# A vision block on eight cores: the gates' norm row spread by DMA through DRAM, and two pauses in the weight loads

**Trace summary.** One profiled execution on the slowest core, in us unless ns is written; L12 is line 12 of the kernel. 1 busy time (PEld: TensorE's weight loads), 2 busy tenths in 40 slices (PEclk: granted clock), 3 DMA queues, 4 the chain that ended last, 5 costly groups with the idle time before them and its releaser, 6 DMA issues.

```text
span 94.0 us, 2145 instructions; the slowest of 8 cores (93.2 to 94.0 us)
## 1 busy us (share of the span) xinstructions
PE 87.6 (93%) x774; PEld 77.8 (83%) x774; DVE 65.6 (70%) x184; ACT 64.5 (69%) x140; POOL 23.3 (25%) x29
## 2 busy tenths in 40 slices
PE   6998999999988999999999999999999999999960
PEld 2175558766867699999999999999999999999940
DVE  1318942899778450566899999999999983364270
ACT  5400035878998799899989899999856776448100
POOL 1300001037796807999800050000000000000000
PEclk9999999999999999999999999999999999999999
DMA  1979989752777687689877860000000000000011
GB/s 21 152 190 256 257 248 343 213 155 66 151 237 232 171 274 181 173 238 266 180 260 176 254 188 0 0 7 0 0 3 0 0 0 0 7 0 0 0 66 66
DMA packets 8257, 11.83 MB, mean 126 GB/s; under 512 B 1384, under 2 KB 3896, under 8 KB 8248
## 3 DMA queue, kind: packets, MB, share of 16 engines
q1 hardware_dynamic: 8104, 11.65, 45.4%
q10 hardware_dynamic: 144, 0.05, 0.2%
HBM read 11.39 MB, written 0.31 MB: 124 GB/s over the span
## 4 chain that ended last, share of the span: by engine, by line
PE 80%; DVE 7%; DMA 6%; SPq 3%; issue 2%
PE ps L657 29%; PE ps L429 29%; DMA xl_raw<-xl 6%; PE ps L614 3%; PE ps L492 3%; PE ps L463 3%; PE ps L530 2%; PE ps L435 1%; SPq L376 1%; SPq L373 1%; PE ps L449 1%; PE ps L585 1%; PE ps L698 1%; PE ps L603 1%; PE ps L442 1%
## 5 line engine op out<-in xcount | busy, mean ns | idle before, releaser
L840 ACT ACTIVATE gel<-u,b_sb 128x304 f32<-128x304 f32 x32 | 17.5, 547 | 8.3 <-DVE u L1058 8.3
L1058 DVE TENSOR_TENSOR u<-ps,r_bc 128x304 f32<-128x304 f32 x32 | 14.9, 469 | 8.0 <-PE ps L657 5.2
L657 PE MATMUL ps<-x_hi,w_hi 128*128 128x304 f32 x64 | 19.7, 309 | 0.1
L429 PE MATMUL ps<-g_hi,w_hi 128*128 128x304 f32 x64 | 19.4, 303 | 0.0
L429 PE MATMUL ps<-g_lo,w_hi 128*128 128x304 f32 x64 | 19.4, 303 | 0.0
L429 PE MATMUL ps<-g_hi,w_lo 128*128 128x304 f32 x64 | 19.3, 302 | 0.0
L657 PE MATMUL ps<-x_hi,w_lo 128*128 128x304 f32 x64 | 19.3, 302 | 0.0
L727 ACT ACTIVATE w_hi<-w_raw 128x512 fp32r<-128x512 f32 x32 | 18.9, 619 | 0.0
L657 PE MATMUL ps<-x_lo,w_hi 128*128 128x304 f32 x64 | 18.9, 303 | 0.0
L1139 DVE TENSOR_TENSOR g_lo<-gel,g_hi 128x304 fp32r<-128x304 f32 x32 | 16.3, 508 | 2.7 <-ACT g_hi L844 2.7
L844 ACT ACTIVATE g_hi<-u,b_sb 128x304 fp32r<-128x304 f32 x32 | 17.2, 537 | 0.0
(11 more groups left out here) (123 smaller groups left out, 107.4 us busy)
## 6 DMA issues: line engine op xcount, KB each, us to landing
w_raw<-w_pieces SPq DMA_DIRECT2D x36, 256.0 KB, 3.6
xl_raw<-xl SPq DMA_DIRECT2D x6, 144.0 KB, 5.4
xl_raw<-xl SPq DMA_DIRECT2D x6, 128.0 KB, 5.2
out<-out_sb SPq DMA_DIRECT2D x2, 152.0 KB, 1.8
con_sb<-consts SPq DMA_DIRECT2D x1, 115.0 KB, 7.4
head_rows<-head_of SPq DMA_DIRECT2D x1, 80.0 KB
vec_sb<-vecs ACTq DMA_DIRECT2D x1, 53.0 KB, 3.1
gate_sb<-gate_w SPq DMA_DIRECT2D x1, 8.0 KB
```

The lines of the kernel that those rows point to most:

```text
L429: mm = pe.matmul(dst, a, b, start=(first and n == 0), stop=(last and n == 2))
L657: mm = pe.matmul(ps[:, HID_BANKS[m % HBUF], 0:TOK], w, x[:, k, :], start=(start and n == parts[0]), stop=(stop and n == parts[-1]))
L840: act.activation(gel[:, m % GBUF, :], u[:, m % UBUF, :], ACT.Gelu, bias=b1_sb[:, m:m + 1]).then_inc(gelu_ok, 1)
L1058: dve.tensor_tensor(u[:, m % UBUF, :], ps[:, HID_BANKS[m % HBUF], 0:TOK], r_bc[:, :], ALU.mult).then_inc(u_ok, 1)
```

**Old kernel.**

| | us |
|---|---|
| time, median of 3 runs (lowest to highest) | 96.07 (95.66 to 96.19) |
| the profiled execution, its own time | 96.09 |
| span of the slowest core in it (all cores 93.2 to 94.0) | 94.0 |
| PE busy | 87.6 (93%) |
| DVE busy | 65.6 (70%) |
| ACT busy | 64.5 (69%) |
| POOL busy | 23.3 (25%) |
| granted TensorE clock, mean by core | 0.995 to 1.000 |
| chain that ended last: PE / DVE / DMA | 80% / 7% / 6% |

**Task.**

```python
def reference(x, ...):                       # x: 64 images, 3 x 96 x 96
    h = tok(x, W_lin, b_lin, class_token, position_embeddings)      # 36 patches of 768 pixels -> 256, + class token
    h = concatenate([cls_tok, h], axis=1)                           # 64 x 38 x 256
    h = h + attn(layernorm(h), w_qkv, w_proj, b_proj, w_dwc, b_dwc) # linear attention, 16 heads of 16, 3-tap convolution
    h = h + ffn(layernorm(h), gate_w, gate_b, rms_w, w1, b1, w2, b2)
    return h

def ffn(x, ...):                             # E = 8 experts, D = 256, H = 512
    logits = xf @ gate_w.T + gate_b
    ms = mean(logits * logits, axis=-1)
    logits = logits * rsqrt(ms + eps) * rms_w
    gates = softmax(logits / 0.5, axis=-1)
    g = top_1(gates)
    norm_g = g / (g + 1e-06)                 # one number per token
    h = gelu(einsum('nd,edh->neh', xf, w1) + b1)
    y = einsum('neh,ehd->ned', h, w2) + b2
    return (y * norm_g[:, None, None]).sum(axis=1)
```

**Patch.** The six matmuls that spread `gate_n` at piece 28 (three products, each of them two matmuls in the profile) and ScalarE's copy of their result go. In their place the SyncE queue, once the last weights are issued, stores `gate_n` to a row of 304 numbers in DRAM in two transfers, waits for both, and loads that row to all 128 partitions of `row_bc` in a third; the final VectorE operations wait for this one. Apart from that the queue's wait before transfer 5 is now for the second `kv_product` in place of the first, and a new wait before transfer 7 is for the second `spread_inverses`.

```diff
--- before.py
+++ after.py
@@ -77,7 +77,7 @@
 
 LOADS = [1] * MT
 IN_FLIGHT = 3
-PAUSE_AT = 5
+PAUSE_KV, PAUSE_Z = 5, 7
 ROWS_AFTER = 1
 ALL_ROWS = 4 * 16
 LAG = 5
@@ -96,7 +96,6 @@
 LO_LATE = 4
 RESIDUAL_AT = (8, 10)
 FIRST_HIDDEN = 4
-GATE_AT = MT - 4
 GROUPS = 4
 GATE_STEPS = 14
 
@@ -179,6 +178,7 @@
         hc2 = sb("hc2", [128, KT, TOK])
         h2 = sb("h2", [128, KT, TOK])
         row_bc = sb("row_bc", [128, TOK])
+        n_home = nc.dram_tensor("n_home", (TOK,), F32).ap()
         r_bc = sb("r_bc", [128, TOK])
         out_sb = sb("out_sb", [128, KT, TOK])
 
@@ -228,7 +228,6 @@
         ps_var2 = ps[0:TT, 1, 0:NT]
         ps_r = ps[:, 1, 0:TOK]
         ps_logit = ps[0:TT, 4, 0:NT * EXPERTS].rearrange("p (t n) -> p t n", t=NT)
-        ps_n = ps[:, 1, 0:TOK]
         by_image = lambda ap: ap.rearrange("p (i s) -> p i s", i=IMG)
 
         toks = [slice(SEQ * i, SEQ * i + TT) for i in TILE0]
@@ -325,7 +324,7 @@
         gate_v = sem("gate_v")
         gate_rms = sem("gate_rms")
         gate_t = sem("gate_t")
-        n_ps = sem("n_ps")
+        n_out = sem("n_out")
         n_ok = sem("n_ok")
 
         hid_ps = sem("hid_ps")
@@ -363,6 +362,12 @@
             n = (TI - SKIP[t]) * SEQ
             found = ps[:, O_BANKS[t][k], 0:n].rearrange("p (i s) -> p i s", s=SEQ)
             return found, conv[:, k, own_cols(t)].rearrange("p (i s) -> p i s", s=SEQ)
+
+        def home_parts(value, home):
+
+            own, skip = own_cols(NT - 1), SKIP[NT - 1] * SEQ
+            yield home[0:own.start].rearrange("(t p) -> p t", p=TT), value[:, 0:NT - 1]
+            yield home[own].rearrange("(t p) -> p t", t=1), value[skip:TT, NT - 1:NT]
 
         block = ctx.enter_context(nc.Block())
 
@@ -397,8 +402,10 @@
             for i, n in enumerate(LOADS):
                 if i >= IN_FLIGHT:
                     sp.wait_ge(ld_w[i - IN_FLIGHT], 16)
-                if i == PAUSE_AT:
-                    sp.wait_ge(kvp_ps, 1)
+                if i == PAUSE_KV:
+                    sp.wait_ge(kvp_ps, 2)
+                if i == PAUSE_Z:
+                    sp.wait_ge(z_ps, 2)
                 sp.dma_start(w_raw[:, first:first + n, :], w_pieces[:, first:first + n, :]).then_inc(ld_w[i], 16)
                 first += n
                 if i == ROWS_AFTER:
@@ -406,6 +413,11 @@
                     sp.dma_start(row_sb[:, :], rows).then_inc(ld_rows, 16)
                     sp.dma_start(head_rows[:, :], head_of).then_inc(ld_rows, 16)
                     sp.dma_start(b1_sb[:, :], b1).then_inc(ld_rows, 16)
+            sp.wait_ge(gate_v, NT + GATE_STEPS)
+            for there, here in home_parts(gate_n, n_home):
+                sp.dma_start(there, here, allow_slow_non_contiguous=True).then_inc(n_out, 16)
+            sp.wait_ge(n_out, 16 * 2)
+            sp.dma_start(row_bc[:, :], n_home.partition_broadcast(128)).then_inc(n_ok, 16)
             for k in range(KT):
                 sp.wait_ge(out_ok, k + 1)
                 sp.dma_start(out[:, k, :], out_sb[:, k, :]).then_inc(stored, 16)
@@ -701,9 +713,6 @@
             mean_of_tokens()
             for m in range(FIRST_HIDDEN, MT):
                 hidden(m)
-                if m == GATE_AT:
-                    pe.wait_ge(gate_v, NT + GATE_STEPS)
-                    broadcast(ps_n, gate_n, n_ps)
                 if m >= LAG:
                     pe.wait_ge(g_lo_ok, m - LAG + 1)
                     back(m - LAG, 0)
@@ -847,9 +856,6 @@
                 if m == 16:
                     act.wait_ge(gate_v, NT + 7)
                     act.activation(lg[:, 2, :, :], lg[:, 1, :, :], ACT.Tanh, scale=GATE_SCALE / 2).then_inc(gate_t, 1)
-                if m == MT - 2:
-                    act.wait_ge(n_ps, 1)
-                    act.activation(row_bc[:, :], ps_n, ACT.Copy).then_inc(n_ok, 1)
 
 
         @block.vector
@@ -1144,7 +1150,7 @@
                 if m >= LO_LATE and POOL_LO + m - LO_LATE < MT:
                     split_lo(ATT_PIECES + POOL_LO + m - LO_LATE, w_lo_dve)
 
-            dve.wait_ge(n_ok, 1)
+            dve.wait_ge(n_ok, 16)
             dve.wait_ge(b2_ok, 1)
             dve.wait_ge(h2_ok, KT)
             for k in range(KT):
```

**Forecast.** From about 40 us on TensorE was taken to bound the kernel, with only the final VectorE operations and the store after it. 96.07 - 0.67 for the matmuls, with 0 for the pauses, gave 95.4 us, between 94.9 and 96.1.

**After the run.** Slower: a run takes 7.7% more time than it did.

The changed kernel takes 103.69 us (median of 5 runs) where the kernel before takes 96.19 in the same series: 1.0766 times as long, 95% interval 1.0679 to 1.0854. In some executions of either kernel the cores of one die show a lower granted clock and the time is longer, so this ratio and the later ones with an interval are taken from the runs without that (here three of five each, 102.85 to 103.69 against 95.66 to 96.19). The prediction was 95.4 us. The profiled execution of the changed kernel took 103.44 us, with spans of 99.0 to 101.6 us.

What follows compares the result with a forecast made beforehand.

Steps and rivals of the forecast that it cites:

- The way of the row through DRAM: Norm row's store and load, 3.6 us each, put it in place near 80 us, ten to spare before 90 us.
- When the norm would be ready: Norm ready at piece 23, five pieces of 1.69 us ahead of piece 28, so near 72 us.
- The worth of the six matmuls: Six matmuls spreading the norm in TensorE's stream: taking them out brings everything behind forward by 0.67 us.
- The pauses: Transfers 7 and 8 land near 29.5 and 29.9 us, ahead of ScalarE's need; 0 us, perhaps 0.1 to 0.3 either way.
- The risk of a loss: ScalarE waits for piece 7 or 8 ahead of `x_hi`; feed-forward starts 1.5 us later, 96.9 us; slower had chance 0.1.

**Why the prediction was wrong.**

The prediction said 95.4 us, and faster with a chance of 0.6; the time was 103.7 us. The loss is the store of the norm row to DRAM as 304 neighbouring pieces of 4 bytes: stored as one contiguous piece, the kernel is back at 96.2 us.

- **The way of the row through DRAM, said to be off the path with ten microseconds to spare: wrong, and this is the loss.** Two transfers were priced like a weight load of 256 KB, 3.6 us each. The store took 16.1 us to land on the slowest core and the load 5.5, 21.6 us in place of 7.2. The store's 1.2 KB went as 304 pieces of 4 bytes to neighbouring addresses of DRAM, and there they land slowly. It seems that the two cores of a pair delay each other: one core's store landed 3.5 to 7.8 us before the other, and both rows were there within 0.7 us. With 1.2 KB of other numbers stored as one contiguous piece the kernel took 96.22 us in place of 103.69. With the same 304 pieces put 512 bytes apart, and the row loaded from another array, it took 96.52 us, and the queue waited at most 1.3 us for them in place of up to 16.2. Divided over more DMA engines, the pieces landed no sooner (104.86 us). The failing step of the reasoning was to price a transfer by bytes from rows of large contiguous ones. That the DMA engines were free was true, and did not matter.
- **When the norm would be ready: 72 us by an estimate, 75.4 measured.** The trace of the kernel before has it at 74.9 us on its slowest core, so this could be read and was not. The gate's last step stands at the end of VectorE's work on piece 23, after its `g_lo`. The 3.4 us would have done no harm to a way of 7 us.
- **The worth of the six matmuls, 0.67 us: right.** With the matmuls gone, the row (of other numbers) stored as one contiguous piece, and the old pause, the kernel was 0.62% faster than before (0.9938, 0.9912 to 0.9964), 0.6 us of 96.
- **The pauses, counted as 0: wrong by 0.8 us.** They alone made the kernel before 0.87% slower (0.49 to 1.24%). The prediction checked the weight transfers 7 and 8 against the time at which ScalarE wants them, and these did come in time. It did not follow the rule of three in flight on to transfers 10 and 13: on the slowest core the transfers 7, 10 and 13 took 3.75, 4.96 and 3.54 us one behind the other, the last landed at 37.8 us, and ScalarE had waited for weights twice, 0.86 and 0.37 us, ahead of the row that the feed-forward part starts from. So the change would have been no gain even with a fast store: with one contiguous piece and the new pauses it measured 1.0051 (0.9996 to 1.0107).
- **The risk of a loss** was looked for in ScalarE's wait for weights, with 96.9 us. That wait exists, though at transfers 10 and 13, but the large risk lay in the one operation for which no row of the kernel before had a like: a store of single numbers, whose very flag in the code says that it is slow and non-contiguous.

The account of the slowest core: final operations start 6.6 us later (97.40 against 90.78 us), because the row lands 6.2 us after TensorE's last product and that product itself ends 0.4 us later than on the slowest core before (about the pauses' 0.8 us less the 0.6 that the matmuls gave back, though cores of one kernel differ by as much); and 1.0 us more, as both halves of the final operations now stand behind the row. Together 7.6 us, the difference of the spans.

What stays open: what in the memory makes neighbouring small writes slow, whether they are served one after another, and why two cores meet there although each has a row of its own. With 76 such pieces in place of 304 the later store of a pair took 9.8 us where a quarter of 16.1 is 4, so the price is not simply one per piece. At which distance between the pieces the cost ends was not measured either, only that it is gone at 512 bytes. The load after the spread stores read another array, so nothing is known of a load that would have to gather them again. The row's way through DRAM with the old pause and the scattered store was not run.

**What to carry to other kernels.**

A store that turns partitions into a row writes one piece per number: price it by its pieces and by where they lie, not by its bytes. For 304 of them side by side in DRAM, store and load took 20.1 to 22.6 us together; have that time, or first bring the numbers into one partition. Where a queue keeps three transfers in flight, a pause is paid by every third transfer after it, so follow it to the last one that an in-order engine must have before a critical step. When a prediction rests on an operation that no row of the trace contains, the range has to be as wide as that ignorance.

**What the runs showed of the hardware.**

- 304 stores of 4 bytes to 1,216 neighbouring bytes took 8.8 to 16.6 us to land; the same number, 512 bytes apart, kept the queue waiting 1.1 to 1.3 us after their issue; 76 within 304 bytes took 4.5 to 10.6 us. While the 304 neighbouring ones were under way the DMA engines' busy share on core 1 was 0.12 in the first 0.6 us and 0.00 to 0.04 after that.
- A load of the freshly written row took 2.9 to 4.7 us after a contiguous store. After the scattered ones it took 4.8 to 5.5 us on the core of a pair that was last, and 8.5 to 13.7 us on the one that was first.
- A VectorE subtraction of two arrays took 1.55 us in one kernel and 0.62 in another, both times beside a run of GpSimd subtractions; what differed, as far as the traces show, is the moment at which it began among them.
